# Self attention in another order: q/k projection between the long score tiles, and a quarter of the block transfers on ScalarE's queue

## The diff under test

The product with v of head h-1 keeps units 0 to 3 between the score tiles 0 to 3 of head h; units 4 to 11 come together after tile 7 (the last head keeps its own order). The projection of q and k is made one head ahead instead of two, in four parts ahead of score tiles 4 to 7. ScalarE begins the transfers from partition group 3: one low transfer after tile 5, one after tile 6, two after tile 7, and four high ones after the last copy of the head before's output. VectorE turns all four low tiles after tile 5, where it turned two after tile 4 and two after tile 5.

```diff
-UNITS_AT = ([0], [1], [2], [3], [4, 5], [6, 7], [8, 9], [10, 11])
...
@@ SyncE, low transfers; the high ones in the same way
-                    for a in range(4):
+                    for a in range(3):
                         for k in range(4):
-                            move_blocks(a, k, HALF, 0, HALF).then_inc(low_moved, 16)
+                            move_blocks(sp, a, k, HALF, 0, HALF).then_inc(low_moved, 16)
...
@@ ScalarE
+                def move_low(h, k):
+
+                    act.wait_ge(blocks_turned, (b * HEADS + h) * TURNED + HALF)
+                    if h > 0:
+                        act.wait_ge(pv_done, b * (HEADS * 12) + (h - 1) * 12 + HALF)
+                    move_blocks(act, 3, k, HALF, 0, HALF).then_inc(low_moved, 16)
+
+                def move_high(h):
+                    act.wait_ge(blocks_turned, (b * HEADS + h) * TURNED + TURNED)
+                    if h > 0:
+                        act.wait_ge(pv_done, b * (HEADS * 12) + h * 12)
+                    for k in range(4):
+                        move_blocks(act, 3, k, 0, HALF, NT).then_inc(high_moved, 16)
...
+                    for k in ([0] if t == 5 else [1] if t == 6 else [2, 3] if t == 7 else []):
+                        move_low(0, k)
+                move_high(0)
                 take_v(1)
-                take_qk(2)
                 for h in range(1, HEADS):
                     for t in range(NT):
+                        if h + 1 < HEADS and t >= 4:
+                            take_qk(h + 1, [t - 4])
                         self_exp(h, t)
                         if t == 4:
                             take_out(h - 1, 0)
+                        for k in ([0] if t == 5 else [1] if t == 6 else [2, 3] if t == 7 else []):
+                            move_low(h, k)
                     take_out(h - 1, 1)
+                    move_high(h)
                     if h + 1 < HEADS:
                         take_v(h + 1)
-                    if h + 2 < HEADS:
-                        take_qk(h + 2)
...
@@ TensorE
                 project_v(1)
-                project_qk(2)
...
                 for h in range(1, HEADS):
                     for t in range(NT):
+                        if h + 1 < HEADS and t >= 4:
+                            project_qk(h + 1, [t - 4])
                         scores(h, t)
-                        use_probs(h - 1, UNITS_AT[t] if h < HEADS - 1 else LAST_UNITS_AT[t])
+                        if h == HEADS - 1:
+                            use_probs(h - 1, LAST_UNITS_AT[t])
+                        elif t < 4:
+                            use_probs(h - 1, [t])
                     if h + 1 < HEADS:
+                        use_probs(h - 1, range(4, 12))
                         project_v(h + 1)
-                    if h + 2 < HEADS:
-                        project_qk(h + 2)
...
@@ VectorE
-                        if t == 4:
-                            turn_low(h, 0)
-                            turn_low(h, 1)
                         if t == 5:
-                            turn_low(h, 2)
-                            turn_low(h, 3)
+                            for n in range(HALF):
+                                turn_low(h, n)
```

More of the change, by code:

```diff
@@ L487, in decoder_block, with move_blocks @@
         block = ctx.enter_context(nc.Block())
+        def move_blocks(queue, a, k, block, to, count):
+            src = turned_b.rearrange("p (b k) n -> p b k n", k=4)[a * BLK:(a + 1) * BLK, block:block + count, k, :]
+            dst = probs_t.rearrange("p b a t j -> p b a (t j)")[k * BLK:(k + 1) * BLK, to:to + count, a, :]
+            return queue.dma_start(dst, src)
         @block.sync
@@ L510, in _ @@
                          xp[:, 0:1, :].to_broadcast([P, 2, D])).then_inc(zeros_out, 16)
[L512 to L516, removed]
             def batch_io(b):
@@ L537, in batch_io @@
                         sp.wait_ge(pv_done, b * (HEADS * 12) + h * 12)
-                    for a in range(4):
+                    for a in range(3):
                         for k in range(4):
-                            move_blocks(a, k, 0, HALF, NT).then_inc(high_moved, 16)
+                            move_blocks(sp, a, k, 0, HALF, NT).then_inc(high_moved, 16)
             for b in range(0, BATCH - 1):
```

## The computation

```python
x = x + _L0_attn_ref(_layernorm(x), gamma, w_qkv, w_out)      # self attention, 8 heads of 128

qkv = jnp.einsum('bnc,fc->bnf', xn, w_qkv)
...
sim = jnp.einsum('bihd,bjhd->bhij', q * scale_attn, k)
sim = jnp.where(causal_mask, neg, sim)
attn = jax.nn.softmax(sim, axis=-1)
out = jnp.einsum('bhij,bjhd->bihd', attn, v)
```

## Baseline

| | before |
|---|---|
| median of 3 runs | 2726.37 us (2725.19 to 2728.48) |
| profiled execution, its own time | 2728.24 us |
| profiled execution, span | 2726.1 us |
| mean granted TensorE clock | 0.935 |
| busy: PE / DVE / ACT | 2379.9 / 1538.5 / 920.1 us (87% / 56% / 34%) |
| share of the chain of waits: PE, SPq, DVE, DMA | 57%, 20%, 10%, 6% |
| PE idle ahead of L1036 (product with v) | 231.1 us, 215.1 of it for transfers |

### Profiler output for the unedited kernel

How to read it: one execution, slowest core, us unless ns; L and a number is a source line. 1 busy time by engine, 2 the same in 40 slices (tenths; PEclk the granted TensorE clock), 3 DMA queues, 4 the chain that set the end, 5 groups by cost and what they waited for, 6 DMA issues and landing times.

```text
span 2726.1 us, 42082 instructions
## 1 busy us (share of the span) xinstructions
PE 2379.9 (87%) x15332; PEld 1573.8 (58%) x15333; DVE 1538.5 (56%) x4508; ACT 920.1 (34%) x1960; POOL 309.3 (11%) x418
## 2 busy tenths in 40 slices
PE   7777899998787899998777989998777989969998
PEld 4444566665444665665444665664443765649997
DVE  4445477854554468855445567845445567743443
ACT  3233133653332134553222134643222234622221
POOL 2000011110000010210000010200000010122111
PEclk9888999998898999998888999998888999989999
DMA  4444400002544300003454200003544100042111
GB/s 127 94 101 94 82 16 1 2 14 66 112 106 87 82 1 1 2 14 75 110 109 97 62 1 1 2 14 84 113 104 98 39 1 1 2 165 71 58 52 37
DMA packets 245150, 156.78 MB, mean 58 GB/s; under 512 B 23995, under 2 KB 236168, under 8 KB 244584
## 3 DMA queue, kind: packets, MB, share of 16 engines
q1 hardware_dynamic: 240216, 141.35, 22.9%
q0 software_dynamic: 4752, 13.02, 1.4%
HBM read 39.29 MB, written 14.32 MB: 20 GB/s over the span
## 4 chain that ended last, share of the span: by engine, by line
PE 57%; SPq 20%; DVE 10%; DMA 6%; issue 3%; ACT 2%; POOL 2%; DVEq 0%; POOLq 0%; ACTq 0%
SPq L516 20%; PE ps L1319 11%; PE ps L1349 6%; PE ps L1036 5%; DMA arena<-arena 5%; PE ps L1415 5%; PE ps L1429 4%; PE ps L1095 4%; PE ps L1284 4%; PE ps L1017 3%; DVE arena L1598 3%; PE ps L972 2%; PE ps L907 1%; PE ps L923 1%; PE ps L1150 1%
## 5 line engine op out<-in xcount | busy, mean ns | idle before, releaser
L1036 PE MATMUL ps<-arena 128*128 128x512 f32 (+3 forms) x768 | 341.4, 564 | 231.1 <-DMA arena<-arena 215.1
L858 ACT ACTIVATE arena<-ps 128x512 f32<-128x512 f32 (+1 forms) x640 | 320.1, 552 | 272.5 <-PE ps L1319 269.7
L786 ACT ACTIVATE arena<-ps,neg_max 128x128 f32<-128x128 f32 (+7 forms) x256 | 189.8, 741 | 641.0 <-DVE neg_max L1583 640.7
L1319 PE MATMUL ps<-arena 32*128 32x256 f32 (+1 forms) x2560 | 386.7, 379 | 0.0
L1036 PEld LDWEIGHTS ps<-arena 128*128 128x128 f32 x768 | 157.7, 214 | 353.8 <-DMA arena<-arena 221.3
L1598 DVE STREAM_TRANSPOSE arena<-arena 128x512 f32<-128x512 f32 (+3 forms) x384 | 195.0, 552 | 265.0 <-DMA arena<-arena 263.9
L1319 PEld LDWEIGHTS ps<-arena 32*128 32x128 f32 x2560 | 272.7, 184 | 111.8 <-issue 72.9
L1284 PE MATMUL ps<-arena 32*128 32x512 f32 (+3 forms) x1536 | 332.5, 523 | 3.9 <-ACT arena L848 3.9
L1017 PE MATMUL ps<-arena 128*128 128x512 f32 (+3 forms) x768 | 321.9, 532 | 4.1 <-ACT arena L764 3.0
L1017 PEld LDWEIGHTS ps<-arena 128*128 128x128 f32 x768 | 157.1, 211 | 176.7 <-issue 153.4
L990 PE MATMUL ps<-turned_t,arena 128*128 128x512 f32 x512 | 230.1, 599 | 1.1 <-ACT turned_t L751 1.1
(11 more groups left out here) (218 smaller groups left out, 3213.2 us busy)
## 6 DMA issues: line engine op xcount, KB each, us to landing
arena<-arena SPq DMA_DIRECT2D x512, 128.0 KB
arena<-arena SPq DMA_DIRECT2D x512, 64.0 KB
arena<-in_w_qkv SPq DMA_DIRECT2D x32, 384.0 KB, 3.9
arena<-in_w SPq DMA_DIRECT2D x2, 4096.0 KB, 16.7
xres_ids<-sorted_res SPq DMA_DIRECT2D x35, 129.0 KB, 2.2
xin<-sorted_rows SPq DMA_DIRECT2D x35, 128.0 KB, 2.0
xin<-in_x SPq DMA_DIRECT2D x4, 1024.0 KB, 5.3
w_out<-in_w_out SPq DMA_DIRECT2D x1, 1024.0 KB
```

Source lines behind the costliest of these rows:

```text
L786: nc.scalar.activation(probs[:, TRI[t]:TRI[t] + n], ps[:, buf:buf + 2, :].rearrange("p a n -> p (a n)")[:, 0:n], ACT.Exp, bias=neg_max[:, ...
L858: nc.scalar.activation(mprobs_t[n % BUFS][:, j, 0:QUARTER + more], ps[:, item_bank(n, j), 0:QUARTER + more], ACT.Exp).then_inc(mexp_done, 1)
L1036: nc.tensor.matmul(ps[:, 6 + g, t0 * P:BANK].rearrange("p (t a j) -> p t a j", a=4, j=BLK), v_rows[h % 2][:, kb, :], probs_t[:, u, :, t0:H ...
L1319: return nc.tensor.matmul(ps[:, item_bank(n, j), kb * QUARTER:kb * QUARTER + n_q], k_heads_t[rows_j, g, keys_at:keys_at + P], q_heads_t[ro ...
```

## On the chip

The kernel now needs 7.7% less time.

| | before | after |
|---|---|---|
| median | 2725.78 us (4 runs, 2723.43 to 2728.48) | 2516.93 us (4 runs, 2508.62 to 2524.84) |
| ratio, 95% interval | | 0.9233 [0.9202, 0.9265] |
| profiled execution, span | 2726.1 us | 2506.6 us |
| mean granted TensorE clock | 0.935 | 0.978 |
| busy: PE / DVE / ACT | 2379.9 / 1538.5 / 920.1 us | 2319.2 / 1536.6 / 911.8 us |

The account below looks back on a forecast made before the run. Bound by a loop through block transfers and TensorE in turn; a head falls from 37.0 to about 28.8 us, 8.2 us in each of some 27 intervals, or 221 us, giving 2505 us, range 2440 to 2590.

Parts of the forecast that it names:

- A head's loop runs through both transfer rounds and TensorE in turn: Steady self-attention head: 16 low issues, landing, 16 high issues, landing 3.24 us later, then PV units 4, 5 and score tile 5.
- the high wait: TensorE's wait for high transfers before PV units 4 and 5 (3.78 us) and score tile 5 (2.37 us); predicted to leave the score tiles.
- At the full clock TensorE's work is about 26 us a head: TensorE in a steady head: 28.95 us of work before, put at about 26 us at the full clock.
- A head falls to about 28.8 us: Time of a steady head: from 37.0 to about 28.8 us, 8.2 us less.
- Some 27 intervals gain it: Head intervals over four batches, nearly seven each: 8.2 us saved in each of some 27, or 221 us.
- The transfer loop without the products with v: Block-transfer loop of a head with the PV units taken out: about 28 us by the same prices.
- Each of the two rounds gets 2.6 us shorter: SyncE issues 12 instead of 16 per round, 2.6 us off each; high round gains less, its transfer engines already 83% busy.
- The four issues and the copy of v ahead of the first exp: ScalarE's queue before the next head's first exp, for which score tile 2 waits: 2 to 3 us new TensorE idle time.
- The projection between the long tiles: The q/k projection (7.03 us) between tiles 4 to 7 lets TensorE reach score tile 5 while high transfers land.
- The way to a slower kernel: ScalarE's issues stall on full transfer engines, 2 us instead of 0.65, exps queue behind; head 40 us, about 2810 us; slower 0.04.

## Afterwards

### Why the prediction was right

The forecast was 2505 us, and the kernel took 2516.93 (before: 2725.78). The main cause of the gain is that TensorE no longer waits for the high transfers (the second 16 block transfers of a head, for score tiles 4 to 7) in the middle of its score tiles. Before, units 4 and 5 of the product with v, which need them, stood ahead of score tile 5, so TensorE idled until the high transfers had landed: 231.1 us ahead of the products with v in the whole run, 215.1 of it ended by transfers. After the change that idle time was 19.1 us. With the new order of the work alone, all transfers left on SyncE's queue, the kernel took 2558.9 us, 167 of the 209 us saved; with only units 4 to 11 moved behind tile 7 and the low blocks turned at tile 5, the projection of q and k left in its old place, 2562.63 us, 163 of them. How much of that the turning brings by itself was not measured.

Point by point:

- *A head's loop runs through both transfer rounds and TensorE in turn, and the change takes the high wait out of the score tiles.* Right. With the new order alone the chain of waits of a head held nothing but turning, issues and landings, 29.71 us long; a head fell from 36.83 to 29.81 us. In the whole change TensorE is on the chain with 8.2 us a head, but behind ScalarE's exp and not behind the high transfers.
- *At the full clock TensorE's work is about 26 us a head.* Right: 26.21 us in a head after the change, against 28.95 in one before. Four products behind an idle wait of 8 us had taken 3.78 us at a granted clock of 0.50, the lower level, 1.2 GHz, where four behind other matmuls took 1.67; in the head after the change the granted clock was 1.00, 2.4 GHz. In the whole run the same instructions took 61 us less. The Trainium skill, "TensorE: Matmul & The Clock Gate", Part 1 (The HAM clock gate), tells that the gate lets half of the pulses through when the engine has been idle; the clock of 0.50 behind the wait agrees with it.
- *A head falls to about 28.8 us.* Right, 28.56. *Some 27 intervals gain it.* Off: 24 did, with 198.5 us; the four intervals from head 0 to head 1 took 2 us more in all, and 23 us came from outside these intervals. That the total came so near is in part luck.
- *The transfer loop without the products with v comes to about 28 us too.* The sum is too large by its own prices. In the trace before, a loop with all 32 issues on SyncE's queue is 29.7 us: 15 issues of each round ahead of the last one (9.65 and 11.33), two landings (2.06 and 3.24) and the high turning's 1.70 us, taken for either turning. Less 2.6 us for each round that is 24.5 us, less 2.6 for the low round only 27.1. The changed kernel has no such loop on its chain; with only ScalarE's four low transfers kept, where that loop does bind, it is 27.93 us long in the trace, and a head took 27.43 us.
- *Each of the two rounds gets 2.6 us shorter, the high one gaining less.* For the low round this held: ScalarE's quarter of it by itself saves 66 us against the new order alone (2.4 us a head). The high round got shorter too, but the kernel lost by it, and here the forecast failed: with the four high transfers given back to SyncE the kernel took 2493.35 us, 24 us less than with the change. In that kernel the high round took 15.31 us from its first issue to its landing; in a head of the changed kernel its traffic ended after about 13.4 us (an estimate: 246 GB/s up to 681.60 us, 41 behind it, first issue at 668.20). That took it off the chain, and ScalarE's four issues, ahead of the next head's first exp, put a longer path in its place.
- *The four issues and the copy of v ahead of the first exp leave TensorE 2 to 3 us idle.* Right in kind, a little large: 54.2 us in 30 waits for the exp, 1.8 us each, up to 3.2. The forecast did not set this price against what it buys. Against the kernel with these four issues on SyncE's queue, the idle time ahead of the products with v is 30 us less (48.8 to 19.1), and that ahead of the score tiles 44 us more (12.9 to 57.2).
- *The projection between the long tiles lets TensorE reach tile 5 while the high transfers land.* Failed as a cause: with all transfers on SyncE's queue, leaving the projection in its old place made the kernel 3.7 us slower out of some 2560. There it is filler, about as good in either place. In the whole change its place was not tested; two of its four parts, 1.72 us each, stand on the chain there.
- *The way to a slower kernel, issues of 2 us on ScalarE's queue:* did not come. ScalarE's issues had a median of 0.60 us, and the four high ones beside SyncE's took 0.60, 0.90, 0.86 and 0.86 us, the longest of the run 1.76 us.

The Trainium skill, "DMA: Bandwidth & Descriptors", section "Issuing engines are not separate DMA queues", states that beginning transfers on several engines at once saves only the sequencer's time, as all of them run on the same 16 engines. The high round agrees: with all issues on SyncE's queue the engines moved 187 to 199 GB/s in the later part of the round, and with a quarter of them begun by ScalarE 196 to 198, while the median time from a high issue of SyncE's to its landing rose from 3.1 to 4.9 us. The section adds that this time is usually small beside the transfer; the low round here shows the reverse: with the new order alone the issues ahead of the last low one took 9.64 us, and the last landed 2.03 us later.

The four intervals from head 0 to head 1, which gained nothing, took 132.9 us together instead of 149.1 with ScalarE's high issues given back to SyncE, against 146.8 before; so these issues took a gain of about 14 us away there. Part of that is a shift, since the first exps of heads 1 to 7 stand behind such issues and that of head 0 does not: the stretch from the last head to the next batch's first is 336.0 us after batch 0 with them, and 342.2 without.

Left open: why the changed kernel's runs spread over 16 us, where those of before spread over 5; its fastest run had a mean granted clock of 0.978, its slowest 0.971. With the order of before, a quarter of the transfers begun on ScalarE's queue, its high issues behind the copies of v, q and k, took 2595.03 us, but moving these issues behind ScalarE's first exps was not tried in the new order.

### What to carry to other kernels

When an engine waits on a transfer in the middle of work that the next transfer needs, move the waiting work behind that work: here eight moved units a head, with the turning moved to match, brought 163 us, and where the projection stood made 3.7 us of difference. Before splitting a round of issues over a second queue, ask what will stand behind the issues on the second engine, and set that wait against the shorter round: the same split brought 66 us in the low round, whose issues ScalarE placed among its last exps, and cost 24 us in the high round, whose issues stood ahead of the exp that TensorE waits for. Two remedies for one wait do not add: the new order alone brought 167 us, the second queue alone 131, both together 209.

### What the runs showed of the hardware

In the kernel before, an issue of a block transfer on SyncE's queue took about 0.60 us for 64 KB and for 128 KB alike in stretches in which the transfer engines were 43 to 45% busy (792.44 to 804.15 and 805.90 to 808.50 us); where they were 93% busy (811.20 to 817.20 us) issues took 0.62 to 1.28 us, and 1.9 us at the longest of the run. On ScalarE's queue in the kernel after the median was 0.60 us too, and ScalarE's other work waited behind it: the four high issues and the copy of v took 4.4 us from the first issue at 695.75 us to the first exp at 700.17.
